# Two rounds of top-p attention on one core: logits at slots 6, 10 and 13, and ScalarE's threshold work at slots 10 and 12 in round 2

**Profiler page.** The page is one execution under the profiler, slowest core; times in us unless marked ns, Lnnn a source line. Parts: engine busy times, 40 slices in busy tenths (PEclk is TensorE's granted clock), DMA queues, the critical chain, the costliest instruction groups (busy, mean ns, idle before and its releaser), DMA issues.

```text
span 2551.3 us, 44283 instructions
## 1 busy us (share of the span) xinstructions
PE 2041.6 (80%) x15407; PEld 1788.0 (70%) x15407; DVE 2050.3 (80%) x3882; ACT 1852.5 (73%) x2915; POOL 772.4 (30%) x1545
## 2 busy tenths in 40 slices
PE   6389999999899993487887786868488882899898
PEld 3168877888787891276776676767377881888888
DVE  4798888888888803988798888888988744999996
ACT  3978888788877637999877797878389621666665
POOL 3243233232433202433444343423244301111110
PEclk9689999999999996699988898989799895999999
DMA  3012222222222341022333332332133336455451
GB/s 95 4 53 91 95 93 90 83 95 92 86 91 89 101 134 27 4 87 75 74 58 77 73 82 59 68 86 62 35 79 83 104 79 202 178 196 186 176 198 57
DMA packets 77104, 235.89 MB, mean 92 GB/s; under 512 B 11424, under 2 KB 56352, under 8 KB 56352
## 3 DMA queue, kind: packets, MB, share of 16 engines
q1 hardware_dynamic: 76080, 232.50, 30.5%
q10 hardware_dynamic: 752, 0.16, 0.0%
HBM read 220.30 MB, written 12.34 MB: 91 GB/s over the span
## 4 chain that ended last, share of the span: by engine, by line
PE 33%; DVE 23%; ACT 18%; issue 11%; DVEq 9%; ACTq 3%; DMA 2%; SPq 0%; POOL 0%; POOLq 0%
PE ps_lg L1506 5%; PE ps_tp L1550 4%; PE ps_r L1560 4%; PE ps_r L1575 4%; PE ps_a L1575 4%; ACT unread L782 4%; PE ps_a L1560 4%; ACT e_ring L749 3%; DVE cand L1172 3%; DVEq L1418 3%; DVE e_ring L1408 3%; DVE w_buf L1165 3%; DVE e_ring L1087 3%; DVEq L1234 2%; PE ps_r L1710 2%
## 5 line engine op out<-in xcount | busy, mean ns | idle before, releaser
L854 ACT COPY at_ring<-ps_tp 128x512 f32<-128x512 f32 x512 | 288.8, 579 | 296.2 <-PE ps_tp L1550 291.7
L1506 PE MATMUL ps_lg<-k_t,q_cur 64*128 64x512 f32 x1024 | 291.5, 693 | 195.4 <-DVE e_ring L1087 188.9
L782 ACT ACTIVATE unread<-e_ring,minus,rate 128x4096 uint8<-128x4096 f32 x108 | 410.6, 3802 | 4.6
L1550 PE MATMUL ps_tp<-ident,e_ring 128*128 128x128 f32 x1728 | 280.8, 288 | 114.4 <-ACT at_ring L854 114.1
L1087 DVE TENSOR_SCALAR_CACHE_REDUCE e_ring<-ps_lg 128x2048 f32<-128x2048 f32 x108 | 247.5, 2292 | 122.5 <-PE ps_lg L1506 118.3
L1172 DVE MAX8 cand<-w_buf 128x8 f32<-128x256 f32 x1024 | 340.1, 411 | 0.1
L1550 PEld LDWEIGHTS ps_tp<-ident,e_ring 128*128 128x128 f32 x1728 | 207.4, 147 | 184.3 <-ACT at_ring L854 137.3
L573 POOL TENSOR_SCALAR tgt<-zrow 128x1 f32<-128x1 f32 x64 | 128.5, 2008 | 609.4 <-ACT e_ring L749 487.2
L1506 PEld LDWEIGHTS ps_lg<-k_t,q_cur 64*128 64x128 f32 x1024 | 98.4, 206 | 299.0 <-DVE e_ring L1087 194.4
L1165 DVE SCALAR_TENSOR_TENSOR w_buf<-e_ring,hi 128x4096 f32<-128x4096 f32 x54 | 242.2, 4485 | 68.5 <-ACT hi L845 60.4
L1291 DVE SCALAR_TENSOR_TENSOR e_ring<-e_ring,vst 128x4096 f32<-128x4096 f32 x43 | 191.3, 4482 | 20.7 <-issue 20.7
(11 more groups left out here) (363 smaller groups left out, 4897.1 us busy)
## 6 DMA issues: line engine op xcount, KB each, us to landing
adj_ring<-in_adjt SPq DMA_DIRECT2D x128, 1024.0 KB, 5.1
e_ring<-in_adj SPq DMA_DIRECT2D x16, 2048.0 KB, 7.9
adj_ring<-in_adj SPq DMA_DIRECT2D x16, 2048.0 KB, 7.6
q_cur<-q_scratch SPq DMA_DIRECT2D x64, 64.0 KB, 2.5
e_ring<-in_x SPq DMA_DIRECT2D x4, 512.0 KB, 6.8
z_scratch<-z_out SPq DMA_DIRECT2D x16, 128.0 KB, 1.8
k_t<-z_scratch SPq DMA_DIRECT2D x16, 128.0 KB, 2.1
k_t<-in_x SPq DMA_DIRECT2D x16, 128.0 KB, 2.3
```

The source lines that it names most:

```text
L782: sc.activation(unread[:], exps_of(T), (ACT.Relu, ACT.Sign)[kind], bias=minus1[:], scale=rate[:, k:k + 1], accum_out=sums[:, k, kind:kind ...
L854: sc.copy(at_ring[:, i % 4, :], ps_tp[:, use % 2, :]).then_inc(tp_out, 1)
L1506: mm = t_.matmul(ps_lg[:, u, 512 * c:512 * c + 512], q_cur[rows, g % 2, P * j:P * j + P], k_t[rows, col:col + 512], start=True, stop=True)
L1550: mm = t_.transpose(bank[:, P * i:P * i + P], exps_of(T)[:, P * blk:P * blk + P], ident[:])
```

**Old kernel.**

| what | value |
|---|---|
| median of three runs | 2550.34 us |
| the profiled execution: its time, its span | 2553.14 us, 2551.3 us |
| busy over the span: PE, DVE, ACT, POOL | 80%, 80%, 73%, 30% |
| 100 to 950 us (round 1): PE, DVE, ACT busy of 850 us | 768.23, 695.79, 653.36 us |
| 1120 to 1960 us (inside round 2): PE, DVE, ACT busy of 840 us | 641.73, 716.53, 679.46 us |
| DVE waits for logits, 120 to 950 us | 57.0 us, 20 times |
| two successive groups of round 2 begin their take-in on DVE at | 1307.48 us, 1377.28 us |
| passes of the long way of zeroing (`settle`), all in round 2 | 14 tiles, 7 groups |

**Reference program.**

```python
h = maximum(layernorm(x), 0)
for n in range(2):                       # the two rounds
    logits = (Xa @ W1.T @ W2.T) @ (Xa @ W3.T).T
    probs = softmax(logits)
    A = probs where the sorted cumulative sum is under 0.9, else 0   # top-p
    A = A / A.sum(-1)
    Xf = R @ Xf                          # R = (adj + I) / row sums
    Xa = A @ Xa
    Z += Xf @ U1[n].T + Xa @ U2[n].T
x = x + layernorm(h + Z) * ln_g + ln_b
h = maximum(layernorm(x), 0)
x = x + softmax(mask(leaky_relu(e_src + e_dst))) @ (h @ W)           # graph attention
```

**Change tried.** On TensorE, in both rounds, the first half of the logits of the group after next moves from slot 8 to slot 6, the second half from 13 to 10, the third from 15 to 13; the fourth stays at slot 1. On ScalarE, in round 2 alone, `border2(a)` moves from slot 9 to slot 10, and `second(b)` from slot 11 to slot 12, right ahead of `probe2(b)`. Nothing is added or left out.

```diff
@@ ScalarE, work(n, g, s), round 2
                     if s == 8:
                         guess(n, b)
                         probe(b, 0)
-                    if s == 9:
+                    if s == 10:
                         border2(a)
-                    if s == 10:
                         probe(b, 1)
-                    if s == 11:
+                    if s == 12:
                         second(b)
-                    if s == 12:
                         probe2(b)
                     if s == 14:
                         border2(b)
@@ TensorE, the slots of a group
                     for s in range(16):
-                        if g + 2 < NP and s == 8:
+                        if g + 2 < NP and s == 6:
                             logits(n, g + 2, 0, 0)
+                        if g + 2 < NP and s == 10:
+                            logits(n, g + 2, 0, 1)
                         if g + 2 < NP and s == 13:
-                            logits(n, g + 2, 0, 1)
-                        if g + 2 < NP and s == 15:
                             logits(n, g + 2, 1, 0)
                         if chunk(n, g, s + 2):
                             turns(*chunk(n, g, s + 2))
```

**Outcome.** The kernel now needs 3.0% more time.

The changed kernel takes 2627.02 us (2625.56 to 2632.18, four runs) where the kernel before, run beside it, takes 2550.69 us (2546.19 to 2557.63, four runs): a ratio of 1.030, with a 95% interval of 1.0273 to 1.0328. The forecast was 2620 us.

What follows compares the result with a forecast made beforehand. TensorE and ScalarE were taken to bound round 1, VectorE round 2. Detours of 99 us, less about 25 us of replaced waits and 0 to 10 us gained in round 1, led to 2620 us, range 2588 to 2658.

Steps and rivals of the forecast that it cites:

- The mechanism: Round 2, each group: TensorE's slot 10 waits for VectorE's take-in, delaying hi(a); 8.2 us after a stall, else about 6.
- The gross sum: Round 2, 14 groups, some 7 following a long one: 7 x 8.2 + 7 x 6 = 99 us of added time.
- The amount taken off for old waits: Round 2: new waits replace some of VectorE's present waits, up to 62 us; about 25 us taken off.
- ScalarE's later passes for tile b end about when VectorE asks for them, so I add nothing: Round 2, second tile of a group: ScalarE's later passes were to cost VectorE no extra time, 0 us.
- the detour: Round 2, each group: logits half, transpose, copy, border2 run serially before VectorE gets hi(a); 8.2 us or about 6 us.
- VectorE's 57 us of waits shrink off the path: Round 1: border at slot 5 precedes the wait and PE's work is unchanged, so 0 to 10 us gained.
- The rival: Both rounds: TensorE and ScalarE set the pace in more groups, earlier logits remove waits; about 2530 us, chance of faster 0.05.

**Why the prediction came out, and which of its terms did not.**

The kernel became 76 us slower, 2627.02 us against 2550.69. The main cause is the second half of the logits at slot 10 instead of 13: with that one half moved, beside ScalarE's two moves, the kernel took 2624.44 us; with ScalarE's two moves alone 2553.69 us; and with all of the change but the second and third halves 2544.81 us.

In what follows a take-in is VectorE's reading of one half of a tile's logits out of PSUM, and `hi` the threshold that ScalarE makes for a tile (`border2` writes it in round 2) and that VectorE needs to cut that tile. Each group of two tiles begins with the take-in of the first half, and TensorE may write the second half only when that take-in has ended.

**The mechanism was right in 12 of 13 groups.** I forecast that TensorE would wait in slot 10 for VectorE's first take-in of a group, that ScalarE's copy and `border2(a)` would be held behind it, and that VectorE would then wait for the very `hi` of the first tile: 8.2 us after a long group and about 6 us after a short one. (A group is long when its tiles take the long way of zeroing, `settle`, and short otherwise.) In the changed kernel these waits are 7.8 to 8.4 us after the six long groups; after the seven short ones they are 6.1 to 6.3 us, with two of 7.6 and 8.6. Before, VectorE did not wait there at all after long groups, and 2.4 to 3.5 us after the later four short ones. In the group with 8.6 us TensorE did not stand at all; ScalarE was in a 3.80 us pass over the second tile and came late to its copy. In the group with 7.6 us the half took 3.50 us at a granted clock of 0.55. And in the first three of the 13 groups the wait was not new: VectorE waited there 6.7 us each before, and 7.2 to 7.5 us with ScalarE's two moves alone. The size of 8.2 us rests on the clock. Busy time by stretch in the changed kernel shows it: during a stand, in the half right behind it, and in a half with TensorE at work right before it (stretch and its length; busy time of PE, PEld, DVE, ACT and POOL; granted clock; DMA share; GB/s).

```profile
1612.00:1627.00 15.00, 0.00 (x0) 0.00 (x0) 14.28 (x21) 1.97 (x4) 3.81 (x11) 0.56 0.00 0
1627.90:1631.70 3.80, 3.77 (x9) 1.25 (x9) 0.00 (x0) 0.00 (x0) 0.00 (x0) 0.50 0.00 0
1644.50:1646.50 2.00, 2.00 (x10) 0.73 (x9) 2.00 (x7) 2.00 (x1) 1.37 (x8) 1.00 0.37 29
```

Behind the stand the half ran at a granted clock of 0.50, the level of 1.2 GHz, in 3.79 us; in the third stretch a half took 1.99 us at 1.00, the level of 2.4 GHz. The Trainium skill says in "TensorE: Matmul & The Clock Gate", section "What's actually happening", that half rate is the default, given to an idle array, and that activity brings the full rate. The trace agrees. It says in "PSUM — Partial Sum Buffer", section "Engine vs sequencer instructions", that TensorE's matmuls start and complete in program order and ScalarE's queue is strictly first in, first out. The trace agrees: nothing behind slot 10's half ran on TensorE while it stood, as the first of these lines shows.

**The gross sum was right, 99 us forecast and 96.4 us measured** in 13 groups, six after long ones (I had counted 14, half of them after long ones). The first three groups give 21.0 us of the 96.4, in place of 20.1 us before.

**The amount taken off for old waits was too small.** VectorE had some 62 us of waits in round 2 before, and of these I took off 25 us as replaced by the new ones, without working the figure out. In fact 31.5 us of earlier waits for `hi` were replaced and 24.2 us of waits for the second half vanished, together 55.7 us.

**"ScalarE's later passes for tile b end about when VectorE asks for them, so I add nothing" was right for ScalarE and left out TensorE.** The wait for `hi` of the second tile grew by 2.9 us. The term that was wrongly put at nothing is another: TensorE, stopped three slots earlier, came late to the fourth half in slot 1 of its next group, and VectorE waited 20.1 us for it where it had waited none. Part of that lateness is a late load: just ahead of the fourth half TensorE waited for an adjacency tile, 10.7 us in nine of the 13 groups, against 1.6 us before. This cost hides behind the larger one: with ScalarE's two slots put back, and so with `hi` of the first tile in time after long groups, the kernel still took 2605.76 us, 55.6 us over the kernel before. It had then 53.9 us of waits for the fourth half, 23.7 us for `hi` of the second tile and 29.5 us for `hi` of the first, 107.1 us in all against 56.3 before. The position of `border2(a)`, together with that of `second(b)`, makes only the 21 us from there to 2627.02; those same two moves cost 3.5 us when the half stands at slot 13. The prediction told the detour as if `border2` were the cost. It is the wait that is put early on an engine that runs in program order.

**Round 1 was forecast to gain 0 to 10 us and lost 12 to 14.** The step that failed is that "VectorE's 57 us of waits shrink off the path". They did not shrink, they moved: from 57.0 us (20 times) they went to 64.2 us (13 times), and VectorE no longer waited for the second half and waited for the fourth instead. Here are VectorE's take-ins and `under`s in one group of round 1 of the changed kernel, in order of time:

```profile
708.75 2.29 DVE L1085 TENSOR_SCALAR_CACHE_REDUCE e_ring<-ps_lg 128x2048 f32<-128x2048 f32 x1
...
710.97 4.48 DVE L1163 SCALAR_TENSOR_TENSOR w_buf<-e_ring,hi 128x4096 f32<-128x4096 f32 x1
...
715.55 2.29 DVE L1085 TENSOR_SCALAR_CACHE_REDUCE e_ring<-ps_lg 128x2048 f32<-128x2048 f32 x1
...
734.40 2.29 DVE L1085 TENSOR_SCALAR_CACHE_REDUCE e_ring<-ps_lg 128x2048 f32<-128x2048 f32 x1 [4.45 <-PE ps_lg L1504]
```

and TensorE's two halves that bound it:

```profile
711.10 1.99 PE L1504 MATMUL ps_lg<-k_t,q_cur 64*128 64x512 f32 x8 [2.88 <-DVE e_ring L1085]
...
732.37 1.99 PE L1504 MATMUL ps_lg<-k_t,q_cur 64*128 64x512 f32 x8
```

TensorE waits 2.88 us for VectorE at slot 10 (41.3 us in 13 groups between 140 and 850 us, where the kernel before shows no such wait), runs to slot 1 without VectorE, and VectorE waits 4.45 us for what slot 1 writes; from that take-in at 734.40 to the end of the next group's first one, at 763.15 (760.86 + 2.29), it is 28.75 us. So the two engines wait for each other once a group, in a closed loop. A group took 53.27 us instead of 52.15, twelve groups 13.4 us. With only the first half moved, to slot 6, a group took 52.23 us; with only the second moved, to slot 10, 53.47 us. That the loop, and not something smaller at slot 10, makes all of that 1.1 us a group is read from these traces; I did not test it apart.

**So the total was close because errors cancelled.** Forecast: 99 - 25 - 5 = 69 us. Measured by terms: 96.4 - 55.7 + 20.1 + 2.9 = 63.7 us of waits in round 2 (62.4 us by the times in the trace), and 12.2 us in round 1, together some 76 us. Against the forecast the old waits took off 30.7 us more and the detours 2.6 us less, while the two waits put at nothing brought 23.0 us and round 1 cost 12.2 us where a gain of 5 us had been put in. That these errors nearly cancel is luck. The rival, in which TensorE and ScalarE set the pace and the kernel takes 2530 us, did not occur. What there was of it lies in the first half at slot 6, which beside ScalarE's moves brought 8.9 us (2553.69 to 2544.81 us). With the second half at slot 10 that gain was not seen: the kernel with the first half at 8 and the third at 15 took 2624.44 us, the changed one 2627.02.

**What to carry to other kernels.**

On an engine that runs in program order, a piece of work that waits for another engine holds back all that stands behind it, and of every engine fed from there. Before moving such a piece earlier, ask when its wait can end; if it ends no earlier than before, the move only puts more work behind the wait. Then follow each thing that the releasing engine will want next, all of them and not only the first: when ScalarE made the first in time again, the next two waits took over most of the loss.

**What the runs showed that I had not expected.**

- A wait that looks like the whole cost can cover two others. Giving back the slots of `border2(a)` and `second(b)` removed 21 of 76 us; the waits for the fourth half rose from 20.1 to 53.9 us over 13 groups, and those for the second tile's `hi` from 3.5 to 23.7 us.
- The stand reached a third queue. The load of an adjacency tile stands in SyncE's queue behind two stores of what ScalarE makes in slot 11, so ScalarE, held by TensorE, held the load as well. SyncE's wait for ScalarE there grew from 222.3 to 326.7 us (1100 to 2010 us of the trace). TensorE then waited for the tile 10.7 us over 13 groups of the changed kernel, and 22.9 us with ScalarE's two slots put back, where it was 1.6 us before.
- ScalarE's moves cost 3.5 us alone and 21 us beside the early half: costs of two reorderings do not add.
